# Turning the edge ends' coordinates with VectorE block transposes in a GNN layer

## The edit

VectorE, once the gather has landed, copies the eight coordinate columns into a 128x32 tile (its other columns are zero) and turns that in 32x32 blocks: block q then holds, in partitions 32q to 32q+7, the coordinates of edges 32q to 32q+31 of each tile. Four transfers, one for each block and each writing to both rows of `feat_t`, put them in place: blocks 0 and 1 by SyncE, 2 and 3 by ScalarE. TensorE's transpose and ScalarE's copy are gone.

```diff
--- before.py
+++ after.py
@@ -27,6 +27,7 @@
 FEAT = EDGE_DIM + 2
 COORDS = 2 * E_TILES
 MSG_ROW = H + 1
+BLOCK = 32
 
 WINDOW = 112
 SEARCH = 256
@@ -226,7 +227,8 @@
         ends_in = [sb(f"ends_in{b}", [P, 2, E_TILES, ROW]) for b in range(RING)]
         ends_norm = [sb(f"ends_norm{b}", [P, 2 * E_TILES, H]) for b in range(2)]
         ends_t = sb("ends_t", [P, 2 * E_STEP])
-        coords = [sb(f"coords{b}", [COORDS, P]) for b in range(RING)]
+        coords = [sb(f"coords{b}", [P, BLOCK]) for b in range(RING)]
+        coords_in = sb("coords_in", [P, BLOCK])
         feat_t = [sb(f"feat_t{b}", [P, 2, E_STEP]) for b in range(RING // 2)]
         hidden_e = sb("hidden_e", [P, E_STEP])
         msg = [sb(f"msg{b}", [P, E_TILES, MSG_ROW]) for b in range(RING)]
@@ -274,7 +276,7 @@
         edge_loaded = [sem(f"edge_loaded{b}") for b in range(RING // 2)]
         attr_loaded = [sem(f"attr_loaded{b}") for b in range(RING // 2)]
         coords_moved = [sem(f"coords_moved{b}") for b in range(RING)]
-        coords_turned, coords_copied = sem("coords_turned"), sem("coords_copied")
+        coords_staged, coords_turned = sem("coords_staged"), sem("coords_turned")
         gathered = [sem(f"gathered{b}") for b in range(RING)]
         msg_stored = [sem(f"msg_stored{b}") for b in range(RING)]
         x_loaded = [sem(f"x_loaded{b}") for b in range(RING)]
@@ -303,6 +305,11 @@
 
         block = ctx.enter_context(nc.Block())
 
+        def coord_row(s, q):
+
+            row = feat_t[s.slot // 2][EDGE_DIM:EDGE_DIM + 2, s.slot % 2, :].rearrange("s (t p) -> s t p", p=P)
+            return row[:, :, q * BLOCK:(q + 1) * BLOCK]
+
         def load_flag(eng):
 
             eng.wait_ge(flag_known, 1)
@@ -343,11 +350,10 @@
 
             def move_coords(s):
                 b = s.slot
-                wait_apart(sp, coords_copied, s.n + 1, sp_passed)
+                wait_apart(sp, coords_turned, s.n + 1, sp_passed)
                 wait_apart(sp, hidden_e_summed, s.n - RING + 1, sp_passed)
-                for side in range(2):
-                    sp.dma_start(feat_t[b // 2][EDGE_DIM + side:EDGE_DIM + side + 1, b % 2, :].rearrange("o (t p) -> o t p", p=P),
-                                 coords[b][side * E_TILES:(side + 1) * E_TILES, :]).then_inc(coords_moved[b], 16)
+                for q in range(2):
+                    sp.dma_start(coord_row(s, q), coords[b][q * BLOCK:q * BLOCK + COORDS, :]).then_inc(coords_moved[b], 16)
 
             def load_nodes(k):
                 b = k.slot
@@ -548,16 +554,8 @@
                     nc.tensor.matmul(ps_e[:, :], w_src[:, :], ends_t[:, 0:E_STEP], start=True, stop=False)
                     nc.tensor.matmul(ps_e[:, :], w_dst[:, :], ends_t[:, E_STEP:], start=False, stop=False)
                     pe.wait_ge(attr_loaded[e.slot // 2], (e.fills4 + 1) * 16)
-                    pe.wait_ge(coords_moved[e.slot], (e.fills4 + 1) * 32)
+                    pe.wait_ge(coords_moved[e.slot], (e.fills4 + 1) * 64)
                     nc.tensor.matmul(ps_e[:, :], w_feat[:, :], feat_t[e.slot // 2][:, e.slot % 2, :], start=False, stop=True).then_inc(hidden_e_summed, 1)
-
-                def turn_coords():
-
-                    if not own:
-                        return
-                    pe.wait_ge(gathered[own.slot], (own.fills4 + 1) * 32 * E_TILES)
-                    wait(pe, coords_copied, own.n)
-                    nc.tensor.transpose(ps_f[0:COORDS, 0:P], ends_in[own.slot][:, :, :, H].rearrange("p s t -> p (s t)"), ident).then_inc(coords_turned, 1)
 
                 def turn_nodes(edges_copied):
 
@@ -594,7 +592,6 @@
 
                 if not k:
                     begin_messages()
-                    turn_coords()
                     end_messages()
                     if it.turns_first():
                         turn_nodes(0)
@@ -724,13 +720,14 @@
                     wait(act, msg_summed, e.n)
                     nc.scalar.activation(hidden_e[:, :], ps_e[:, :], ACT.Silu, bias=mb1_col[:, :]).then_inc(hidden_e_ready, 1)
 
-                def copy_coords():
+                def move_coords():
 
                     if not own:
                         return
                     act.wait_ge(coords_turned, own.n + 1)
                     wait(act, hidden_e_summed, own.n - RING + 1)
-                    nc.scalar.activation(coords[own.slot][:, :], ps_f[0:COORDS, 0:P], ACT.Copy).then_inc(coords_copied, 1)
+                    for q in range(2, P // BLOCK):
+                        act.dma_start(coord_row(own, q), coords[own.slot][q * BLOCK:q * BLOCK + COORDS, :]).then_inc(coords_moved[own.slot], 16)
 
                 def copy_nodes():
 
@@ -783,7 +780,7 @@
                 scale_centred()
                 if not k:
                     activate_edges()
-                    copy_coords()
+                    move_coords()
                     norm_ends(range(2 * E_TILES))
                     copy_nodes()
                     copy_ends()
@@ -824,6 +821,7 @@
             V = nc.vector
 
             V.memset(w_feat[:, :], 0.0).then_inc(feat_cleared, 1)
+            V.memset(coords_in[:, :], 0.0)
             V.memset(worst[:, :], -1.0)
             V.memset(ones[:, 0:SEARCH], 1.0)
             V.memset(ones[:, SEARCH:], 1.0).then_inc(search_ops, 1)
@@ -1016,10 +1014,15 @@
                         x_stat(ahead, j, next_stats)
                 if new:
                     dve.wait_ge(gathered[new.slot], (new.fills4 + 1) * 32 * E_TILES)
+                    wait(dve, coords_turned, new.n)
+                    V.tensor_copy(coords_in[:, 0:COORDS], ends_in[new.slot][:, :, :, H].rearrange("p s t -> p (s t)")).then_inc(coords_staged, 1)
                     for c in range(0, 2 * E_TILES, 2):
                         side, t = divmod(c, E_TILES)
                         last = pair_stats(own_stats, c, ends_in[new.slot][:, side, t:t + 2, 0:H])
                     last.then_inc(ends_stats, 1)
+                    dve.wait_ge(coords_staged, new.n + 1)
+                    wait(dve, hidden_e_summed, new.n - RING + 1)
+                    V.transpose(coords[new.slot][:, :], coords_in[:, :]).then_inc(coords_turned, 1)
                 if not (new or nxt or prev):
                     return
```

## The program it belongs to

```python
h = jnp.maximum(_layernorm(x, axis=-1), 0.0)
edge_input = jnp.concatenate([h[src], h[dst], edge_attr, node_vec[src][:, None], node_vec[dst][:, None]], axis=-1)
messages = jax.nn.silu(edge_input @ mW1 + mb1) @ mW2 + mb2
aggregated = jax.ops.segment_sum(messages, dst, num_segments=n_nodes)
update_input = jnp.concatenate([h, aggregated, node_vec[:, None]], axis=-1)
upd = jax.nn.silu(update_input @ uW1 + ub1) @ uW2 + ub2
return x + (_layernorm(h + upd) * ln_gamma + ln_beta)
```

## Baseline

| | |
|---|---|
| median of 3 runs | 724.14 us (717.66 to 726.25) |
| the profiled execution | 720.56 us, span 718.8 us, granted TensorE clock 0.959 |
| busy: PE, PEld, VectorE, ScalarE, GpSimd | 621.5, 462.5, 574.8, 521.2, 433.7 us |
| ScalarE's `hidden_n` waits for TensorE's sums (L808) | 117.5 us in 73 waits |
| VectorE's `match` waits for windows (L903) | 88.5 us in 31 waits |
| a small VectorE operation, 128x24 (L1040) | 0.16 us |
| mean DMA busy share from 200 to 550 us | 0.81 |

### Its profile

One profiled execution on the slowest core, in us unless ns is written; L12 is line 12 of the kernel. 1 busy time (PEld: TensorE's weight loads), 2 busy tenths in 40 slices (PEclk: granted clock), 3 DMA queues, 4 the chain that ended last, 5 costly groups with the idle time before them and its releaser, 6 DMA issues.

```text
span 718.8 us, 16127 instructions
## 1 busy us (share of the span) xinstructions
PE 621.5 (86%) x3711; PEld 462.5 (64%) x3711; DVE 574.8 (80%) x2032; ACT 521.2 (73%) x1152; POOL 433.7 (60%) x442
## 2 busy tenths in 40 slices
PE   3889998888979898969899898998898898979972
PEld 1447775676667567757686665676676675757762
DVE  5447987789778778958788788798788887969887
ACT  1598986777858685948688677778687786868642
POOL 6777676657655774737477547657577477545000
PEclk9999999999989998979989999999999999999997
DMA  6666687878868788767788877887798797887653
GB/s 151 185 163 160 160 221 194 227 190 216 221 174 233 193 229 208 199 171 187 216 204 228 226 205 192 238 216 190 203 248 205 202 245 201 225 215 158 155 162 122
DMA packets 98688, 142.63 MB, mean 198 GB/s; under 512 B 20970, under 2 KB 66469, under 8 KB 98648
## 3 DMA queue, kind: packets, MB, share of 16 engines
q0 software_dynamic: 19024, 49.51, 34.4%
q1 hardware_dynamic: 64868, 44.03, 22.2%
q10 hardware_dynamic: 14756, 48.66, 20.3%
HBM read 103.23 MB, written 38.70 MB: 197 GB/s over the span
## 4 chain that ended last, share of the span: by engine, by line
DMA 37%; SPq 18%; DVE 17%; issue 13%; PE 7%; POOL 6%; ACT 1%; DVEq 0%; POOLq 0%; ACTq 0%
DMA msgs<-msg 19%; DMA msg_in<-msgs 13%; SPq L411 11%; POOL ends_in L481 6%; DVE stats L876 4%; DVE y_out L941 3%; SPq L349 3%; DMA end_idx<-in_ends 3%; DVE centred L887 3%; SPq L399 2%; DVE msg L914 2%; DVE match L903 2%; DMA ends_in<-in_rows,end_idx 2%; PE ps_hid L535 1%; PE ps_hid L627 1%
## 5 line engine op out<-in xcount | busy, mean ns | idle before, releaser
L481 POOL DMA_INDIRECT ends_in<-in_rows,end_idx x392 | 387.3, 988 | 226.3 <-issue 215.5
L627 PEld LDWEIGHTS ps_hid<-match,msg_in 113*128 113x128 f32 x784 | 103.0, 199 | 121.8 <-DVE match L903 103.3
L717 ACT ACTIVATE ends_norm<-ends_in,minus,rstd 128x128 f32<-128x128 f32 x392 | 160.2, 481 | 15.3 <-DVE minus L1062 14.8
L627 PE MATMUL ps_hid<-match,msg_in 113*128 113x128 f32 x784 | 113.7, 290 | 55.8 <-DVE match L903 55.2
L717 ACT ACTIVATE x_norm<-x_in,minus,rstd 128x128 f32<-128x128 f32 x392 | 155.5, 482 | 0.0
L808 ACT ACTIVATE hidden_n<-ps_hid,node_bias 128x512 f32<-128x512 f32 x98 | 67.1, 685 | 119.8 <-PE ps_hid L627 117.5
L903 DVE SCALAR_TENSOR_TENSOR match<-iota_sb,const_sb,msg_in 112x512 f32<-112x512 f32 x98 | 71.7, 748 | 88.7 <-DMA msg_in<-msgs 88.5
L639 PE MATMUL ps_upd<-w_out,hidden_n 128*128 128x128 f32 x784 | 109.5, 285 | 0.1
L941 DVE SCALAR_TENSOR_TENSOR y_out<-centred,rstd,beta_row 128x128 f32<-128x128 f32 x360 | 107.7, 342 | 0.0
L887 DVE SCALAR_TENSOR_TENSOR centred<-ps_upd,stats,gamma_row 128x128 f32<-128x128 f32 x392 | 106.6, 344 | 0.0
L624 PE MATMUL ps_hid<-h_t,w_node 128*128 128x512 f32 x196 | 102.1, 603 | 0.0
(11 more groups left out here) (80 smaller groups left out, 679.0 us busy)
## 6 DMA issues: line engine op xcount, KB each, us to landing
out<-y_out ACTq DMA_DIRECT2D x48, 512.0 KB
y_out<-in_x_steps POOLq DMA_DIRECT2D x45, 512.0 KB, 7.7
x_in<-in_x_steps ACTq DMA_DIRECT2D x44, 512.0 KB, 4.8
msg_in<-msgs SPq DMA_DIRECT2D x392, 56.4 KB
msgs<-msg SPq DMA_DIRECT2D x49, 258.0 KB
ends_in<-in_rows,end_idx POOLq DMA_INDIRECT x392
feat_t<-in_attr SPq DMA_DIRECT2D x25, 128.0 KB
x_in<-in_x_steps SPq DMA_DIRECT2D x5, 512.0 KB, 4.8
```

The costliest lines, as they stand in the source:

```text
L481: nc.gpsimd.indirect_dma_start(out=dst, out_offset=None, in_=rows, in_offset=bass.IndirectOffsetOnAxis(ap=end_idx[s.slot // 2][:, s.slot % ...
L627: last = nc.tensor.matmul(ps_hid[:, cols(j)], msg_in[k.half][0:WINDOW + 1, j, 0:H], match[k.half][0:WINDOW + 1, j, :], start=False, stop=j ...
L717: return nc.scalar.activation(dst, source, function, bias=minus[was][:, c:c + 1], scale=rstd[was][:, c:c + 1])
```

## Expected

The prediction took the node steps' loop through SyncE's DMA queue as the bound. About 3 us back on SyncE and 3 us on TensorE, against some 9 us added on ScalarE and VectorE, made 724 + 3, about 727 us, range 713 to 745.

## Measured

New time over old: 1.0895, so slower.

The changed kernel took 785.61 us against 723.22 us (medians of ten runs each). The ratio to the kernel before is 1.0895, with a 95% interval of 1.0824 to 1.0967. Some executions of either kernel are slower by some per cent, and every ratio in this document compares only the fast ones, so it is not the quotient of the two medians. The profiled execution has a span of 786.1 us at a granted TensorE clock of 0.914. The prediction was 727 us.

A forecast was written before the change was run, and what follows sets the result against it.

The forecast's parts named there:

- the sum: Whole kernel: about 3 us back on SyncE and 3 us on TensorE, against some 9 us added on ScalarE and VectorE.
- the step that sized them: ScalarE's two added issues: held 1.08 us longer a step, 53 us over 49 steps, mostly taken by 117.5 us of waits.
- ScalarE's 1.33 us of issues in a step: ScalarE, ahead of the copy of the nodes and the norms: two transfer issues a step, at 0.664 us each.
- 9 us coming through for ScalarE and VectorE together: ScalarE and VectorE: of their added time, 53 us and 17 us, some 9 us would lengthen the kernel.
- The transfers' issue time: SyncE's two coordinate transfers a step: still 0.664 us each to issue, no shorter, since they too have few rows.
- the rival in which it fell to 0.35 us: SyncE's loop: shorter issues save 0.63 us a step, up to 31 us, giving 709 us; faster by over 2% had 0.09.
- The wait of SyncE for the coordinates: SyncE's 16.1 us of waits for ScalarE's copy: turning a body earlier removes the 8.0 us one, at most a few us back.
- VectorE's copy and transpose: VectorE's added work in each step: an estimated 0.35 us, 17 us in all, beside 88.5 us of waits for windows.
- TensorE's 49 transposes and ScalarE's 49 copies: Work removed: 13.4 us on TensorE and 12.3 us on ScalarE, neither being what the loop waits for most of the time.

## Review

### Why the prediction was wrong

The kernel became 62 us slower, 785.61 us against 723.22 us, where some 3 us more than before were forecast, 727 us. The runs show two causes, and a third part of some 1.5% is left.

**The main cause is where VectorE's loop lies in its program, and it was in no term of the sum.** The sum counted what VectorE's new operations take and nothing for their code. VectorE runs four bodies in a loop. The change made that loop longer, from 244 to 259 instructions, and moved it, as the code ahead of it grew too. At its new place, instructions 443 to 701 of VectorE's built program counted from 0, every one of the eight turns back fetched code again: 41 more instruction packets of 8 KB in the execution, five of them at each turn, and eight stalls of 7.05 to 10.64 us, 75.9 us together with some short waits of the same line. With four tiny memsets ahead of the loop, which move it by three instructions, the changed kernel fetched nothing in its loop (28 packets instead of 68), the 75.9 us fell to 2.5 us, and the time was 757.64 us, 1.0386 of before (1.0145 to 1.0627) instead of 1.0895. Moved by 15 instructions it was 1.0482 (1.0329 to 1.0634), cut to 255 instructions by a staging tile for each slot 1.0283 (1.0159 to 1.0408), both without stalls. So by these ratios, whose intervals are wide, the stalls make 4 to 6 of the 9 points, some 30 to 45 us. That is less than 75.9 us, and VectorE's waits for the message windows say why: the windows land while it stands still. These waits were 64.0 us with the stalls, and 91.8, 100.3 and 108.5 us in the three kernels without them (moved by 15, by three, cut to 255), 28 to 44 us more.

Length by itself doesn't do it. The kernel before with 16 memsets in VectorE's loop (four in each body) had a loop of 260 instructions, at 446 to 705, took 1.0173 of before, and had no stall. What the traces show is: 443 to 701 is fetched again; 446 to 704, 446 to 705, 458 to 716, 436 to 690, 403 to 646 and 410 to 653 are not. The Trainium skill, "Runtime: NRT & Kernel Launch", section "Instruction fetch mechanics", says that most engines hold two blocks of 256 instructions, and that a taken branch out of these two forces a fetch. By that rule, an estimate: a loop of 259 lies over three blocks only if it starts in one of the last two places of a block, and block borders at 444 and 700, or at 445 and 701, agree with all seven places.

**The second cause is the two added transfers, and the step that sized them failed.** The prediction held that ScalarE's 1.33 us of issues in a step would mostly vanish in its 117.5 us of waits for TensorE's sums, with 9 us coming through for ScalarE and VectorE together. With the loop moved by three and ScalarE's two transfers left out (half of the coordinates then never arrive), the ratio fell from 1.0386 to 1.0147 (1.0027 to 1.0268), some 17 us; the medians were 757.64 and 725.90 us. The reverse test agrees: with two such transfers added to ScalarE in the kernel before, the time was 745.39 us against 724.65, 1.0335 of before (1.0222 to 1.0447), some 21 us. ScalarE's waits for TensorE did shrink there, from 117.5 to 62.1 us, but the copy of the nodes waited 93.2 us behind the issues. That is more than the 51.2 us in the changed kernel, as the added issues there also waited for ScalarE's own copy to be written, so the 21 us are no exact price for the change. Slack that lies in some steps isn't there in the others. The prediction said that the waits were bunched, and then counted them as if they were not. To hand all four transfers to SyncE helped little or not at all: with the loop moved by three and ScalarE issuing none, the kernel took 1.0298 of before (1.0105 to 1.0491), and the coordinate issues had 9% of the chain instead of 3%. Whether the engine's time at issue costs, or also the traffic, wasn't separated.

**What held.** The transfers' issue time stayed, 0.654 and 0.632 us for half the bytes against 0.664 us, so the rival in which it fell to 0.35 us didn't come. The wait of SyncE for the coordinates fell only from 16.1 to 8.2 us, and no gain from it is to be seen. VectorE's copy and transpose took 0.168 + 0.194 = 0.36 us, where 0.35 had been estimated; their size was right.

**What stays open.** Without ScalarE's two transfers and without stalls the kernel still took 1.0147 of before (1.0027 to 1.0268), though TensorE's 49 transposes and ScalarE's 49 copies were gone. VectorE's copy and transpose, 17.7 us in all, are the likely part. Four memsets in each step of the kernel before, 11.6 us in all, made it 1.0173 of before, some 12 us, so small work on VectorE came through almost whole. Leaving out the copy and the transpose themselves, with the transfers kept, moved the median by only 5.5 us, within the scatter of six runs (730.01 to 771.01 against 738.82 to 781.95 us), which neither shows nor excludes it.

### What to carry to other kernels

When a change adds instructions to an engine that runs a loop, count the loop's instructions and look at the instruction queues in the page: 41 more packets there meant a stall at every turn of the loop, and three instructions ahead of it took them away. An idle time "issue" that came once a loop turn, ahead of the loop's first instruction, was code being fetched here and not work. And a small transfer isn't small for the engine that issues it: it held that engine 0.63 us, where the copy and the transpose that it served took 0.17 and 0.19 us. Before such waits are counted as room for added work, see whether they lie in the steps that get the work.

### What the runs showed of the hardware

A refetch is slow here: 7.05 to 10.64 us from the end of the loop to its first operation, in a stretch in which the DMA engines were busy. TensorE's clock fell after it. These are the stretches of one stall (us, busy time and instructions of PE, PEld, DVE, ACT and POOL, granted clock, DMA share, GB/s):

```profile
440.00:452.00 12.00, 12.00 (x80) 9.42 (x79) 11.30 (x42) 10.55 (x25) 9.53 (x10) 1.00 0.74 172
452.00:462.00 10.00, 5.68 (x25) 2.87 (x23) 0.63 (x4) 6.47 (x15) 3.84 (x4) 1.00 0.86 207
462.00:470.00 8.00, 3.08 (x10) 2.55 (x11) 7.34 (x23) 0.69 (x1) 2.03 (x2) 0.61 0.60 189
470.00:482.00 12.00, 12.00 (x75) 9.04 (x74) 11.24 (x42) 8.38 (x18) 9.48 (x10) 0.97 0.65 126
```

TensorE's last sum before the gap ended at 458.4 us. The granted clock was 1.00 from 462 to 463 us and 0.50 from 464 to 470 us, that is 1.2 GHz in place of 2.4:

```profile
462.00:463.00 1.00, 0.00 (x0) 0.00 (x0) 0.34 (x1) 0.00 (x0) 0.00 (x0) 1.00 0.89 282
463.00:464.00 1.00, 0.00 (x0) 0.00 (x0) 1.00 (x5) 0.00 (x0) 0.00 (x0) 0.90 1.02 394
464.00:465.00 1.00, 0.00 (x0) 0.00 (x0) 1.00 (x5) 0.00 (x0) 0.00 (x0) 0.50 1.06 380
```

TensorE had been idle for 8.48 us behind the stall when its sums through `match` came, and their first eight matmuls took 2.08 us, where the next eight took 1.12 us:

```profile
466.92 2.08 PE L623 MATMUL ps_hid<-match,msg_in 113*128 113x128 f32 x8 [8.48 <-DVE match L901]
468.79 1.92 PE L620 MATMUL ps_hid<-h_t,w_node 128*128 128x512 f32 x2
470.50 1.12 PE L623 MATMUL ps_hid<-match,msg_in 113*128 113x128 f32 x8
```

The granted clock of the whole execution was 0.959 before and 0.914 after. From 200 to 650 us, where the eight stalls lie, it was 0.96 before, 0.90 after, and 0.95 in the changed kernel with the loop moved by 15 instructions.
